# Computing two routed experts per token through DRAM in place of all eight densely, in a gated attention and mixture-of-experts layer

## The edit

The kernel is written anew around routed tiles. The tokens form two chunks (groups 0 to 5, and 6 and 7). VectorE finds each token's two experts by max and max_index, and matmuls with a triangle of ones rank the tokens of an expert. GpSimd writes each token's normalized row (high and low f16 part, 512 bytes) by indirect DMA to two places of a table in DRAM that has a region per expert. Pairs of 128-row tiles are loaded from there, transposed, and multiplied by weights whose address comes from a register; 28 pairs serve the first chunk and 12 the second, with tiles to spare for rounding. The down product takes f32 operands, its rows are stored to DRAM, and GpSimd gathers two rows per token. The shared expert stays dense, as 16 units of 256 tokens. The host lays out x, the context and the weights beforehand; the loops are unrolled. The core of the diff:

```diff
-            def hid_low(g, k, c):
...
-            def hid_high(g, k, c):
...
-                    pe.matmul(bank[:, :], wh[:, c:D:C], hT_hi[:, cols], start=True, stop=False)
-                    pe.matmul(bank[:, :], wh[:, c:D:C], hT_lo[:, cols], start=False, stop=False)
-                    pe.matmul(bank[:, :], wl[:, c:D:C], hT_hi[:, cols], start=False,
-                              stop=True).then_inc(done, 1)
...
+CHUNKS = ((0, 6), (6, 8))
...
+    n_tiles = [2 * c // P + E - 1 + (2 * c // P + E - 1) % 2 for c in chunk_tokens]
+    pairs = [n // 2 for n in n_tiles]
+    first_pair = [0, pairs[0]]
+    N_PAIRS = sum(pairs)
...
+        h_rows = [nc.dram_tensor(f"h_rows{k}", [E * (r + P), 2 * H], F16) for k, r in enumerate(region)]
+        y_rows = [nc.dram_tensor(f"y_rows{k}", [n * P, H], F32) for k, n in enumerate(n_tiles)]
...
+        NH, NR, NS, NY, NG = 4, 3, 3, 4, 4
...
+        def add_unit(unit):
+            u = len(units)
+            if unit[0] == "r":
+                order.append(("load", unit[1]))
+                order.append(("turn", unit[1]))
+            units.append(unit)
+            order.append(("unit", u))
+            if u:
+                order.append(("down", u - 1))
+        shared_left = [(g, half) for g in range(G) for half in range(2)]
+        for k in range(G + 3):
+            early = [("norm_stats", 2 * k), ("attn", k - 1), ("norm", 2 * k), ("turn_x", 2 * k), ("h_norm", k - 2),
+                     ("score", 2 * k), ("route", k - 3), ("norm_stats", 2 * k + 1), ("project", k - 1),
+                     ("norm", 2 * k + 1), ("turn_x", 2 * k + 1), ("turn_h", k - 2), ("place", k - 3),
+                     ("score", 2 * k + 1)]
+            for i, (what, g) in enumerate(early):
+                if 0 <= g < G:
+                    order.append((what, g))
+                if what == "place" and g in (CHUNKS[0][1] - 1, CHUNKS[1][1] - 1):
+                    order.append(("table", chunk_of(g)))
+                    order.append(("weigh", chunk_of(g)))
+                if k < 4 and i % 4 == 3:
+                    for e in ((SH, 0, 1), (2, 3, 4), (5, 6, 7), ())[k][i // 4:i // 4 + 1]:
+                        order.append(("split", e))
+                if 4 <= k <= 8 and i in (6, 13) and shared_left and shared_left[0][0] <= k - 3:
+                    add_unit(("s", *shared_left.pop(0)))
+                if k > 8 and i in (2, 5, 8, 11, 13):
+                    add_unit(("r", sum(1 for w in units if w[0] == "r")))
+        done = sum(1 for w in units if w[0] == "r")
+        for q in range(done, pairs[0]):
+            add_unit(("r", q))
...
+        for q in range(first_pair[1], N_PAIRS):
+            add_unit(("r", q))
+            if q == first_pair[1] + 1:
+                for _ in range(2):
+                    add_unit(("s", *shared_left.pop(0)))
+            if q >= first_pair[1] + 2:
+                combine_some(3)
+        for g, half in shared_left:
+            add_unit(("s", g, half))
+        order.append(("down", len(units) - 1))
+        combine_some(B)
...
+            def load_slots(q):
+                k = chunk_of_pair(q)
+                j = 2 * (q - first_pair[k])
+                if j == 0:
+                    sp.wait_ge(tab_ready, k + 1)
+                    fill_pads(k)
+                    sp.wait_ge(scattered[k], 16 * 2 * T * (CHUNKS[k][1] - CHUNKS[k][0]))
+                    sp.wait_ge(padded[k], 16 * (E + 1))
+                _, rows[q] = nc.values_load_multi_w_load_instructions(
+                    tab_row[0:1, k, j:j + 2], engines=[mybir.EngineType.SP], min_val=0,
+                    max_val=E * region[k] + (E - 1) * P,
+                    skip_runtime_bounds_check_because="the table is built from counts that bound it")
+                if q >= NH:
+                    sp.wait_ge(tr_in_ps, q - NH + 1)
+                for i in range(2):
+                    sp.dma_start(h_slot[:, q % NH, i, :], h_rows[k][bass.ds(rows[q][i], P), :]).then_inc(h_landed[q % NH], 16)
+            def store_y(q):
+                k = chunk_of_pair(q)
+                sp.wait_ge(y_copied, q + 1)
+                j = 2 * (q - first_pair[k])
+                sp.dma_start(y_rows[k][j * P:(j + 2) * P, :].rearrange("(i p) h -> p i h", p=P),
+                             y_sb[:, q % NY, :, :]).then_inc(y_stored[q % NY], 16)
...
+                for t in range(T):
+                    for i in range(2):
+                        pool.indirect_dma_start(
+                            out=h_rows[k][:, :], out_offset=bass.IndirectOffsetOnAxis(ap=pos[:, g, i, t:t + 1], axis=0),
+                            in_=h_tok[:, g * T + t, :], in_offset=None).then_inc(scattered[k], 16)
+            def gather(b):
+                k = chunk_of(b // T)
+                if b == CHUNKS[k][0] * T:
+                    pool.wait_ge(y_pos_ready, k + 1)
+                    for i in range(NY):
+                        last = first_pair[k] + pairs[k]
+                        pool.wait_ge(y_stored[i], 16 * len(range(i, last, NY)))
+                if b >= NG:
+                    pool.wait_ge(g_used, b - NG + 1)
+                for i in range(2):
+                    pool.indirect_dma_start(
+                        out=g_sb[:, b % NG, i, :], out_offset=None, in_=y_rows[k][:, :],
+                        in_offset=bass.IndirectOffsetOnAxis(ap=y_pos[:, b // T, i, b % T:b % T + 1], axis=0),
+                    ).then_inc(g_landed[b % NG], 16)
...
+                    act.copy(h_rt[:, i % NR, :, :].rearrange("p a s -> p (a s)"), tr16[:, 0:4 * P]).then_inc(h_rt_ready, 1)
...
+                    act.copy(y_sb[:, q % NY, :, :].rearrange("p a h -> p (a h)"), y_ps[:, 0:2 * H]).then_inc(y_copied, 1)
...
+            def combine(b):
+                dve.wait_ge(g_landed[b % NG], 32 * (b // NG + 1))
+                if b % T == 0:
+                    dve.wait_ge(y_added, shared_of[b // T])
+                link(dve.scalar_tensor_tensor(out=x_tile(b), in0=g_sb[:, b % NG, 0, :], scalar=weight[:, 0, b:b + 1],
+                                              in1=x_tile(b), op0=ALU.mult, op1=ALU.add))
+                ins = dve.scalar_tensor_tensor(out=x_tile(b), in0=g_sb[:, b % NG, 1, :], scalar=weight[:, 1, b:b + 1],
+                                               in1=x_tile(b), op0=ALU.mult, op1=ALU.add)
+                ins.then_inc(g_used, 1)
...
+                    _, vals = nc.values_load_multi_w_load_instructions(
+                        tab_e[0:1, k, 2 * j:2 * (j + n)], engines=[mybir.EngineType.PE], min_val=0, max_val=E - 1,
+                        skip_runtime_bounds_check_because="the table holds a minimum with the last expert")
+                    for i in range(n):
+                        eid[q + i] = vals[2 * i:2 * i + 2]
+                pe.wait_ge(h_landed[q % NH], 32 * (q // NH + 1))
+                if q >= 1:
+                    pe.wait_ge(h_rt_ready, q)
+                for i in range(2):
+                    for part in range(2):
+                        at = part * 2 * P + i * P
+                        ins = pe.transpose(tr16[:, at:at + P], h_slot[:, q % NH, i, cols(part)], ident16[:, :])
+                ins.then_inc(tr_in_ps, 1)
...
+            def gate_up(u):
+                unit = units[u]
+                if unit[0] == "r":
+                    pe.wait_ge(h_rt_ready, unit[1] + 1)
+                    if unit[1] == 0:
+                        pe.wait_ge(w_lo_ready, NE)
                 else:
+                    pe.wait_ge(w_lo_ready, 1)
+                for part, bank in ((0, gate_ps), (1, up_ps[u % 2])):
+                    if part == 0:
+                        if u >= 1:
+                            pe.wait_ge(silu_ready, u)
+                    elif u >= 2:
+                        pe.wait_ge(hid_ready, u - 1)
+                    if unit[0] == "r":
+                        q = unit[1]
+                        for i in range(2):
+                            e = eid[q][i]
+                            hh, hl = h_rt[:, q % NR, 0, cols(i)], h_rt[:, q % NR, 1, cols(i)]
+                            for c in range(2):
+                                o = bank[:, i * 256 + c * P:i * 256 + (c + 1) * P]
+                                at = part * 256 + c * P
+                                pe.matmul(o, w_hi_flat[:, bass.ds(e * 512 + at, P)], hh, start=True, stop=False)
+                                pe.matmul(o, w_hi_flat[:, bass.ds(e * 512 + at, P)], hl, start=False, stop=False)
+                                ins = pe.matmul(o, w_lo_flat[:, bass.ds(e * 512 + at, P)], hh, start=False, stop=True)
...
+                for i in range(2):
+                    for c in range(2):
+                        if unit[0] == "r":
+                            at, w = i * 256 + c * P, w_down_flat[:, bass.ds(eid[unit[1]][i] * 256 + c * P, P)]
+                        else:
+                            at, w = c * 256 + i * P, w_down[:, SH, cols(c)]
```

(228 more changed lines are left out.)

1368 lines of the change are left out of this document (551 added, 817 removed).

## The program it belongs to

```python
x = x + tanh(g_xattn[0]) * xattn(layernorm(x), ctx_1024, W, b, gamma, beta)
...
scores = softmax(h @ gate_w, axis=-1)            # h = layernorm(x), 4096 x 128; gate_w 128 x 8
topk_w, topk_idx = top_k(scores, 2)
topk_w = topk_w / (sum(topk_w, axis=-1, keepdims=True) + 1e-20)
onehot = one_hot(topk_idx, E)
w_per_expert = einsum('nke,nk->ne', onehot, topk_w)
for e in range(E):                               # E = 8, w_gate[e] and w_up[e] 128 x 256
    hid = silu(h @ w_gate[e]) * (h @ w_up[e])
    y = y + w_per_expert[:, e:e + 1] * (hid @ w_down[e])
shared = silu(h @ ws_gate) * (h @ ws_up) @ ws_down
x = x + tanh(g_ffn[0]) * (y + shared)
```

## Where the time went without the edit

| | before |
|---|---|
| median of 3 runs (lowest to highest) | 414.62 us (414.32 to 417.58) |
| span of the profiled execution | 413.8 us |
| PE busy, 3074 matmuls | 346.9 us (84%) |
| VectorE busy | 330.0 us (80%) |
| GpSimd busy | 272.7 us (66%) |
| ScalarE busy | 226.6 us (55%) |
| DMA moved | 9.85 MB, mean 24 GB/s |

### One profiled run, no edit

How to read it: one execution, slowest core, us unless ns; L and a number is a source line. 1 busy time by engine, 2 the same in 40 slices (tenths; PEclk the granted TensorE clock), 3 DMA queues, 4 the chain that set the end, 5 groups by cost and what they waited for, 6 DMA issues and landing times.

```text
span 413.8 us, 9614 instructions
## 1 busy us (share of the span) xinstructions
PE 346.9 (84%) x3074; PEld 228.7 (55%) x3074; DVE 330.0 (80%) x916; ACT 226.6 (55%) x527; POOL 272.7 (66%) x255
## 2 busy tenths in 40 slices
PE   0817876976999799978997899789978998799995
PEld 0707873453756466645664566456645765465564
DVE  3264886979788978897889888988899789878865
ACT  1125865544864395538553756366636664574552
POOL 1132548984778567946795669566965696569763
PEclk9999998899999999999999999999999999999999
DMA  4294310000000000000000000000000000000000
GB/s 130 60 274 112 94 67 0 2 3 0 2 2 25 0 0 0 25 0 0 0 25 0 0 0 25 0 0 0 25 0 0 0 25 0 0 0 25 2 2 27
DMA packets 16295, 9.85 MB, mean 24 GB/s; under 512 B 984, under 2 KB 16280, under 8 KB 16280
## 3 DMA queue, kind: packets, MB, share of 16 engines
q1 hardware_dynamic: 14600, 9.00, 7.6%
q10 hardware_dynamic: 1680, 0.68, 0.6%
HBM read 7.57 MB, written 2.10 MB: 23 GB/s over the span
## 4 chain that ended last, share of the span: by engine, by line
POOL 26%; DVE 26%; issue 18%; PE 14%; SPq 6%; ACT 6%; DMA 2%; POOLq 1%; DVEq 1%; ACTq 0%
POOL hid_lo L339 17%; POOL expo L333 7%; DVE hid L731 5%; DVE x L668 3%; SPq L246 3%; SPq L254 3%; DVE x_all L746 3%; ACT hn L489 2%; DVE weight L721 2%; DVE chosen L715 2%; ACT silu L511 2%; DMA ctx_in<-in_ctx 2%; DVE sum_two L720 2%; DVE proj L657 2%; DVE sum_two L717 2%
## 5 line engine op out<-in xcount | busy, mean ns | idle before, releaser
L339 POOL TENSOR_TENSOR hid_lo<-hid,hid_hi 128x512 f16<-128x512 f32 x144 | 167.6, 1173 | 70.2 <-ACT hid_hi L520 67.7
L731 DVE SCALAR_TENSOR_TENSOR hid<-up_ps,silu 128x512 f32<-128x512 f32 x144 | 98.4, 689 | 34.8 <-ACT silu L511 15.9
L520 ACT CAST hid_hi<-hid 128x512 f16<-128x512 f32 x144 | 88.3, 614 | 66.3 <-DVE hid L731 66.3
L511 ACT ACTIVATE silu<-gate_ps 128x512 f32<-128x512 f32 x144 | 85.2, 592 | 62.0 <-PE gate_ps L976 61.6
L990 PE MATMUL y_ps<-w_hi,hid_hi 128*128 128x128 f16 x576 | 100.1, 219 | 0.5 <-DVE x_all L746 0.3
L991 PE MATMUL y_ps<-w_lo,hid_hi 128*128 128x128 f16 x576 | 100.1, 219 | 0.0
L992 PE MATMUL y_ps<-w_hi,hid_lo 128*128 128x128 f16 x576 | 100.1, 219 | 0.0
L974 PE MATMUL up_ps<-hT_hi,w_hi 128*128 (+1 forms) x144 | 55.6, 386 | 31.8 <-DVE hid L731 30.6
L746 DVE SCALAR_TENSOR_TENSOR x_all<-y_ps,weight,x_all 128x128 f32 (+1 forms) x256 | 71.7, 343 | 7.5 <-PE y_ps L992 6.9
L990 PEld LDWEIGHTS y_ps<-w_hi,hid_hi 128*128 128x128 f16 x576 | 56.3, 98 | 8.8 <-POOL hid_lo L339 1.2
L991 PEld LDWEIGHTS y_ps<-w_lo,hid_hi 128*128 128x128 f16 x576 | 56.3, 98 | 7.3
(11 more groups left out here) (133 smaller groups left out, 484.8 us busy)
## 6 DMA issues: line engine op xcount, KB each, us to landing
out<-x_all SPq DMA_DIRECT2D x8, 256.0 KB, 2.3
x_all<-in_x SPq DMA_DIRECT2D x3, 512.0 KB, 20.1
ctx_in<-in_ctx SPq DMA_DIRECT2D x8, 154.0 KB
w_f<-in_L_ffn_w_gate SPq DMA_DIRECT2D x2, 384.0 KB, 3.9
w_f<-in_L_ffn_w_up SPq DMA_DIRECT2D x2, 384.0 KB, 4.6
w_f<-in_L_ffn_w_down SPq DMA_DIRECT2D x2, 384.0 KB, 5.7
x_all<-in_x SPq DMA_DIRECT2D x2, 256.0 KB, 5.3
gain<-in_L_xattn_gamma ACTq DMA_DIRECT2D x1, 256.0 KB, 16.5
```

Of the source, the lines that this page charges most:

```text
L339: pool.tensor_tensor(hid_lo[:, k % NBUF, c, :], hid[:, (C * k + c) % HBUF, :], hid_hi[:, k % NBUF, c, :], ALU.subtract).then_inc(hid_lo_re ...
L511: act.activation(silu[:, b, :], gate_ps[c][:, :], ACT.Silu, scale=1.0 / (ACT_SCALE * W_SCALE)).then_inc(silu_ready, 1)
L520: act.copy(hid_hi[:, k % NBUF, c, :], hid[:, (C * k + c) % HBUF, :]).then_inc(hid_hi_ready, 1)
L731: dve.scalar_tensor_tensor(out=hid[:, (C * k + c) % HBUF, :], in0=up_ps[c][:, :], scalar=HID_SCALE / (ACT_SCALE * W_SCALE), in1=silu[:, b, :],
```

## Expected

The prediction took the kernel as bound in its expert loop (PE busy 37.8 of 42 us). Front 130 us, 40 pairs 144, two shared rounds 20, six shared units 18, gathers 20 and tail 18 make 350 us, range 300 to 410.

## Timing with the edit

Slower: a run takes 14.5% more time than it did.

The change makes the kernel slower: 475.38 us (median of 4, 472.14 to 477.34) against 414.47 us (median of 4, 413.9 to 417.58), a ratio of 1.1455 (95% interval 1.140 to 1.151). The prediction was 350 us.

A forecast was written before the change was run, and what follows sets the result against it.

The forecast's parts named there:

- the front: Before the first routed tile: nine rounds of 13 us and 13 of start make 130 us, with PE mostly free.
- four shared units: Shared-expert work at the end, within the prediction's term of six shared units left, 18 us in all.
- nine rounds of 13: Front: routed tiles wait for six groups to be routed and scattered; VectorE's remaining work leaves about 14 us per group.
- a round costs what its busiest engine is busy: Front: DVE's stage without products and additions leaves about 14 us per group, so a round was put at 13 us.
- Pairs: Routed tiles: 24 matmuls 1.34 us, down product 1.1, transposes 0.2, copy, handovers, register addressing: 3.6 us each, 40 pairs 144 us.
- strongest way to slower: Register addresses make a pair 5.5 us, indirect transfers near 2 us a round 16: about 455 us; slower overall 0.12.
- Gathers: Routed rows fetched back: GpSimd issues gathers more slowly than a pair runs, adding 20 us.
- Tail: End of the kernel: gathers, additions and store, 18 us.

## Afterwards

### Why the prediction was wrong

It forecast 350 us, a gain of about 64, and gave a slower kernel 0.12; the kernel lost 61. The direction was wrong, and the main cause is the front: it was put at 130 us before the first routed tile, and measured 213.6. Stage by stage:

| stage | predicted us | measured us |
|---|---|---|
| start to the first positions | 65 | 97.7 |
| five further rounds with scatters | 65 | 100.2 |
| positions to the first routed pair (213.6) | 0 | 15.7 |
| two rounds and 28 pairs (to 352.6) | 121 | 139.0 |
| change of chunk (to 362.5) | 0 | 9.9 |
| 12 pairs, two shared units, gathers (to the last rows' copy, 440.8) | 69 | 78.3 |
| four shared units and tail (to 470.4) | 30 | 29.6 |

The first two predicted entries are the 13 us of start and nine rounds of 13, split after four; the others are the sums of the prediction's terms.

**The step that failed: a round costs what its busiest engine is busy.** The prediction took VectorE's share per group in the loop before, about 14 us, and made a round of the new front 13 us long. VectorE needed less than that, 9.4 us busy in a window of 20. But the rounds are one chain through four queues, and what counts is the wait that each queue passes on. Two orders of work were shown to cause a part of it, and a third cause was measured in part. With the same scatters put into gaps of GpSimd's queue, a round went from 19.8 to between 14.4 and 16.0 us, the first routed pair came 21 us earlier, and the kernel took 453.1 us in place of 475.4. With the second group of a round moved ahead of the projection in the first four rounds, the first positions came at 85.3 us in place of 97.7 and the kernel took 461.0. With filler matmuls in TensorE's waits, against its low granted clock (0.50 at 60 to 80 us), those positions came 5.1 us earlier, but the whole did not measurably change; with fillers ahead of most transposes the time was 470.1, and the rounds with scatters kept their 19.9 us, but there a matmul of the shared down product had only gone from 373 to 339 ns. So of the 84 us by which the front was too short in the forecast, the order of the queues is shown for 21 and for 12, in two runs that were not put together; the clock is shown for 5 us or more, some of which may be the same time. The wait from the last positions to the first pair (15.7 us) and the one at the change of chunk (9.9 us) were left out of the sum altogether; both are read from the trace (the last group's eight scatters with the table and the pads beside them, then the pads alone), and no run took them away. What the rest of the front waits for is not taken apart.

**Pairs: the mechanism was right, a size was off.** The sum of 24 matmuls at 1.34 us, 1.1 us of f32 down product, transposes and a copy was 3.6 us, with register addressing as part of it and no row to price it. With fixed addresses a pair takes 3.4 us, with the register about 4.35: the register costs 0.85 us in the 24 matmuls of gate and up, and the 3.6 us held only about 0.2 for it. Putting fixed addresses in made the kernel 25.5 us faster. The prediction's strongest way to slower named register addresses and indirect transfers of 2 us as its two causes and put 76 us on the pairs and 30 on the front. Both causes were there, but the sizes were the other way round: the front took 84 us more than forecast and the pairs about 0.75 us each, 30 us for 40.

**Gathers: right. Tail: right by luck.** The prediction said that GpSimd issues gathers more slowly than a pair runs, and gave 20 us for it. A gather is issued every 1.25 us; with half of them left out the kernel took 448.1 us, 27.3 less; of the 24.5 us by which its profiled execution was shorter, about 18 lay in the stage of the last 12 pairs and 7 in the tail. For the end it added 12 us for four shared units and 18 for the tail, and 29.6 were measured; but the shared units cost nothing there. The last of them ended here, beside the gathers:

```profile
447.64 1.13 PE L999 MATMUL y_ps<-w_down,hid 128*128 128x128 f32 x8 [0.67 <-DVE x_all L803]
```

GpSimd issued the last 16 gathers from 443.45 to 463.57 us, 20 us, and these with the store before them and the additions and the store behind them make up the 29.6. A term too many hid a tail that was sized too small.

**Why slower than before, and not only than predicted.** Before, the attention and routing of one group lay under the expert steps of another, and the first expert matmul came at 67.6 us. After, routed tiles need all six groups of a chunk placed, so only ten of the 56 units (16 shared ones and 40 pairs) lie beside the front. The dense work that was removed pays 90 us behind the first routed tile, and the front takes 147 us back. None of the single changes brings the kernel to 414 us; the gains of 22.2, 14.4, 25.5 and 27.3 us were not run together, and the last two come from kernels that compute something else (fixed experts for each tile; one gathered row per token in place of two), so whether the whole scheme can win is not shown.

### What to carry to other kernels

When dense work is replaced by routed work, cost first the time until the first routed tile can start, as a chain through in-order queues and not as the busy time of any engine; what was hidden under the dense loop comes into the open. Put slow issues (here eight indirect transfers, 9.9 us) where their own engine would wait, and not between another group's input and its next step. Check what register addresses add to the matmuls, and count indirect transfers times their issue interval against the pace of the tiles that they serve.

### What the runs showed of the hardware

- An indirect transfer of 128 rows takes GpSimd 0.95 to 1.0 us and 0.30 us to the next, 1.25 to 1.26 us apart, for scatters of 512-byte and gathers of 512-byte rows alike; for a gather the chain shows 2.5 to 3.0 us from its start on GpSimd until the data is there.
- Matmuls of 128 columns with weights addressed by a register lost 0.06 us or more where a group of three began with a new offset, and nothing within the group (2.20 us for 24, against 1.35 us with fixed addresses).
- The score product of a group took 1.96 us in the front and 1.07 to 1.09 us behind filler matmuls, while the granted clock of 20 to 60 us stood at 1.00: in this trace the column did not follow the length of the instructions there.
